# Moving statistics, normalisation and transposes to other places in the engines' programs of an attention and ternary-FFN layer

### What does this kernel compute?

```python
x = x + _layernorm(attn(_layernorm(x), Wq, bq, Wk, bk, Wv, bv, Wo, bo))   # softmax over causal scores
x = x + _layernorm(ffn(_layernorm(x), w_up, w_down))
# ffn:
h = _bitlinear(hidden_states, w_up, bits)      # act_quant(x) @ weight_quant(w).T
h = jnp.square(jax.nn.relu(h))
out = _bitlinear(h, w_down, bits)
# act_quant: scale = 127 / max|x| of the row, round; weight_quant: s = mean|w|, round(w / s) to -1..1
```

### What does the change do?

In the first stage VectorE takes statistics up to three tiles ahead of the copy `y1_out` in place of one (seven tiles ahead of the V copy in place of five), and ScalarE normalises two tiles ahead in place of one (six in place of five). In the O-projection the transposes of a prepared FFN tile, and ScalarE's copies of them, stand after the second tile that follows the preparation, where they stood after the first. No instruction is added or removed; buffers and semaphores are the same.

```diff
 # VectorE, first stage
-        ln1(0)
+        for i in range(3):
+            ln1(i)
         for i in range(4):
-            ln1(i + 1)
             y1_out(i)
+            ln1(i + 3)
         qk0_out(0)
         for t in range(NT):
             if t + 4 < NT:
                 y1_out(t + 4)
-            if t + 5 < NT:
-                ln1(t + 5)
+            if t + 7 < NT:
+                ln1(t + 7)
             v_out(0, t, BANK[4 + t % 2])
 # ScalarE, first stage
         e.wait_ge(const_done, 1)
-        ln1(0)
+        for i in range(2):
+            ln1(i)
         for i in range(4):
-            ln1(i + 1)
             y1_out(i)
+            ln1(i + 2)
         k_out(0, 0, BANK[6])
         for t in range(NT):
             if t + 4 < NT:
                 y1_out(t + 4)
-            if t + 5 < NT:
-                ln1(t + 5)
+            if t + 6 < NT:
+                ln1(t + 6)
 # ScalarE, O-projection
             if i in Q1_AT:
                 q1_rs(Q1_AT.index(i))
-            if i - 1 in Q1_AT:
-                q1_out(Q1_AT.index(i - 1))
+            if i - 2 in Q1_AT:
+                q1_out(Q1_AT.index(i - 2))
 # TensorE, O-projection
-            if i - 1 in Q1_AT:
-                if i - 1 == Q1_AT[0]:
+            if i - 2 in Q1_AT:
+                if i - 2 == Q1_AT[0]:
                     e.wait_ge(sum_read, 4 * H)
-                q1_transposes(Q1_AT.index(i - 1))
+                q1_transposes(Q1_AT.index(i - 2))
```

### What did one profiled run look like?

How to read it: one execution, slowest core, us unless ns; L and a number is a source line. 1 busy time by engine, 2 the same in 40 slices (tenths; PEclk the granted TensorE clock), 3 DMA queues, 4 the chain that set the end, 5 groups by cost and what they waited for, 6 DMA issues and landing times.

```text
span 2442.2 us, 32793 instructions; the slowest of 8 cores (2427.6 to 2442.2 us)
## 1 busy us (share of the span) xinstructions
PE 2266.3 (93%) x11266; PEld 1057.0 (43%) x11266; DVE 1310.8 (54%) x2014; ACT 781.2 (32%) x1009; POOL 168.5 (7%) x304
## 2 busy tenths in 40 slices
PE   3789999989999999988999899999999999999998
PEld 2344444434444444433434344454445444544443
DVE  3535666665656666666336876165427433643513
ACT  4423344434444433444542121142014202421221
POOL 0000000000001000000110001000000000000000
PEclk9899999999999999999999999999999999999999
DMA  8427777773547554577456445213522251224221
GB/s 211 138 52 196 209 219 216 207 224 104 153 142 177 162 140 127 143 192 196 88 168 228 168 147 190 84 56 117 191 69 79 95 189 53 87 102 165 79 70 69
DMA packets 101104, 348.19 MB, mean 143 GB/s; under 512 B 11952, under 2 KB 28368, under 8 KB 94160
## 3 DMA queue, kind: packets, MB, share of 16 engines
q1 hardware_dynamic: 64512, 201.36, 25.9%
q0 software_dynamic: 36432, 144.74, 21.9%
HBM read 329.27 MB, written 50.33 MB: 155 GB/s over the span
## 4 chain that ended last, share of the span: by engine, by line
PE 79%; DVE 6%; DMA 4%; issue 4%; ACT 3%; DVEq 3%; ACTq 0%; POOL 0%; SPq 0%; POOLq 0%
PE psB L936 15%; PE psA L1185 13%; PE psA L1166 11%; PE psB L945 7%; PE psB L1166 7%; PE psA L1132 5%; PE psB L1185 5%; PE psB L1040 4%; PE psB L1043 4%; DMA wbuf<-wffl 3%; PE psA L1010 3%; PE psB L1132 2%; PE psT L1104 2%; PE psB L952 1%; DVE stats L513 1%
## 5 line engine op out<-in xcount | busy, mean ns | idle before, releaser
L822 ACT ACTIVATE pt<-psA,negC 128x1024 bf16<-128x1024 f32 (+1 forms) x320 | 313.8, 982 | 461.0 <-PE psA L1010 460.6
L1185 PE MATMUL psA<-wst,q2fm 128*128 128x512 fp8e4 x1536 | 336.6, 379 | 0.0
L1166 PE MATMUL psA<-wst,q1fm 128*128 128x512 fp8e4 x1280 | 280.2, 379 | 0.0
L936 PE MATMUL psB<-y_fm,wk 128*128 128x512 bf16 x1024 | 242.6, 385 | 16.9 <-DVE vg L525 6.7
L945 PE MATMUL psB<-wv,y_fm 128*128 128x512 bf16 x1024 | 247.0, 389 | 4.0 <-DVE qh L530 4.0
L936 PE MATMUL psB<-y_fm,wq 128*128 128x512 bf16 x1024 | 239.7, 382 | 9.2 <-DVE qh L530 5.3
L1185 PEld LDWEIGHTS psA<-wst,q2fm 128*128 128x128 bf16 x1536 | 149.0, 98 | 175.2
L1040 PE MATMUL psB<-pt,ones_bf 128*128 128x512 bf16 (+3 forms) x640 | 171.3, 350 | 41.0 <-DVE pt L627 32.5
L1166 PEld LDWEIGHTS psA<-wst,q1fm 128*128 128x128 bf16 x1280 | 124.9, 98 | 150.2
L554 DVE TENSOR_REDUCE wst_c<-wbuf 128x1 f32<-128x1024 f32 x128 | 153.0, 1211 | 52.3 <-DMA wbuf<-wffl 52.3
L566 DVE SCALAR_TENSOR_TENSOR tq<-wbuf,th_w,wq_n 128x1024 fp8e4<-128x1024 f32 x128 | 164.4, 1284 | 19.4 <-issue 2.0
(11 more groups left out here) (117 smaller groups left out, 2280.4 us busy)
## 6 DMA issues: line engine op xcount, KB each, us to landing
wbuf<-wffl SPq DMA_DIRECT2D x256, 512.0 KB, 4.8
wst<-t_sp POOLq DMA_DIRECT2D x128, 512.0 KB, 4.5
xt<-x SPq DMA_DIRECT2D x16, 1024.0 KB, 11.7
t_sp<-tq SPq DMA_DIRECT2D x128, 128.0 KB, 2.7
xr<-x POOLq DMA_DIRECT2D x16, 1024.0 KB, 6.8
out<-hb SPq DMA_DIRECT2D x16, 1024.0 KB, 4.5
wk<-wkl POOLq DMA_DIRECT2D x16, 512.0 KB, 8.5
wq<-wql POOLq DMA_DIRECT2D x16, 512.0 KB, 11.9
```

The costliest lines, as they stand in the source:

```text
L822: e.activation(out=p_t[g % 3][:, 0:w], in_=S2[g % 2][:, 0:w], func=ACT.Exp, bias=negC[:, hd:hd + 1], scale=1.0).then_inc(exp_done, 1)
L936: mm = e.matmul(bank, w[:, c * 128:(c + 1) * 128], y1_fm[:, c * S + r * 512:c * S + (r + 1) * 512], start=(c == 0), stop=(c == DC - 1))
L1166: mm = e.matmul(ffn_bank(gu), q1fm[:, c * 512 + t * 128:c * 512 + (t + 1) * 128], wslice(si, c % 8), start=(c == 0), stop=(c == DC - 1))
L1185: mm = e.matmul(ffn_bank(gu), q2fm[c // 16][:, (c % 16) * 512 + t * 128:(c % 16) * 512 + (t + 1) * 128], wslice(si, c % 8), start=(c == 0) ...
```

### What were the times without the change?

| | |
|---|---|
| median of 3 runs (lowest to highest) | 2442.28 us (2438.32 to 2443.72) |
| profiled execution: its own time / span of its slowest core | 2443.74 / 2442.2 us |
| spans of the 8 cores | 2427.6 to 2442.2 us |
| granted TensorE clock, mean over a core | 0.983 to 0.985 |
| TensorE matmul busy | 2266.3 us (93%) |
| VectorE busy | 1310.8 us (54%) |
| ScalarE busy | 781.2 us (32%) |
| GpSimd busy | 168.5 us (7%) |
| chain that ended last | TensorE 79%, VectorE 6%, DMA 4%, issue 4%, ScalarE 3%, VectorE queue 3% |

### What was expected?

The prediction took TensorE, its queue in program order, to set the end. From 2442.3 us it took 26 us for the first stage and 19 us for the O-projection, giving 2397 us, range 2388 to 2410.

### What happened to the run time?

Faster: a run takes 2.6% less time than it did.

The kernel with the change takes 0.9736 of the time before (95% interval 0.9713 to 0.976): of 2442.2 us that leaves about 2378 us, 64 us less (58 to 70). The forecast was 2397 us, in a range of 2388 to 2410. Two of the four timed executions had one die at a lower granted clock; the ratio leaves them out, and the median of all four is 2403.34 us.

A forecast was written before the change was run, and what follows sets the result against it.

The forecast's parts named there:

- the price of the transposes at full clock: First stage: 12 tiles of transposes at 1.87 us each, 22.4 us of the 107.2 us of TensorE work between projection and last V chain.
- VectorE's time for a pair of tiles in the O-projection: O-projection: VectorE becomes the limit at 32.1 us a pair against TensorE's 29.5; 5 to 6 us return as bank waits.
- The subtraction: O-projection: 25.7 us of waits gone, less 5 to 6 us back as waits for a bank, gives about 19 us gained.
- the 25.7 us: O-projection, tiles 7 to 15: 157.7 us taken against 132 needed, the excess all waits for the quantised tile.
- The mechanism of the first stage: First stage: two tiles ahead cuts the loop of waits for the normalised tile; TensorE needs 7 us a tile, 26 us gained.
- Another term: First stage: 2 us left for the rest, taken off the gain.
- The start: First stage: the copy of tile 3 now stands behind the statistics of tile 5, costing 1.5 us.
- The way to a slower kernel: First stage: landings beyond 33 us make VectorE wait, 11 us a tile, O-projection keeps bank waits, 2455 us; slower 0.02.

### Why was the prediction wrong?

The forecast was 2397 us, 45 us less than before: 26 in the first stage and 19 in the O-projection. The traces show 40 and 25.6.

**What made the kernel faster.** In the first stage TensorE's transposes of a tile waited for its normalisation, which came only after the statistics that stood behind the copy of the tile before it, a ring of about 7.9 us through TensorE, VectorE and ScalarE against 4.3 us of matmuls. With the statistics and the normalisation taken ahead, the waits went (27.9 us in nine waits) and with them the lower clock that followed most of them (12 us of busy time); the stage ended at 141.9 us in place of 181.8. In the O-projection TensorE waited four times, 20.7 us in all, for the prepared FFN tile; with a second tile of matmuls to cover the preparation that stretch took 132.2 us in place of 157.7, 17 us of it from less waiting and 8.6 us from a granted clock of 1.00 in place of 0.94. Each part was run alone: the first-stage part gained 36 us (32 to 41), the later transposes in the O-projection 24 us (20 to 29), the whole change 64 us (58 to 70).

**The step that failed: the price of the transposes at full clock.** The forecast took the 16 transposes of a tile at 1.87 us, from a row that stands right behind a wait of TensorE, and counted them so among the work that stays. That was the price at the lower clock of 1.2 GHz, tail included. At the full 2.4 GHz the next group starts after 0.89 us. For the 12 tiles of the first stage each was 0.98 us too dear, 11.8 us of the 19 by which the forecast fell short. Matmuls of 512 columns had been priced at full clock (6.92 us for 32), so the sum mixed the two clocks. The trace of before showed the other price too, 1.06 us with the tail, for the 16 transposes at 52.32 us, which follow matmuls without a wait. Even before the change the twelve groups of that stage took only 14.2 us, start to next start, where the forecast counted 22.4.

**A second term that failed: VectorE's time for a pair of tiles in the O-projection.** The forecast said that waits for the prepared tile would go, that VectorE would become the limit, and that 5 to 6 us would come back as waits for a bank. That mechanism was right: TensorE waited for banks three times, 3.8 us in all, VectorE was busy for 27.9 of every 30 us between 1340 and 1430 us, and the last two waits ended 30.2 us apart (1386.47 and 1416.68 us). But VectorE took 30.2 us for a pair of tiles, 20.6 with preparation and 9.6 without, where the forecast had 32.1, 21.4 and 10.7; the trace of before has 9.6 us too for a tile without preparation. By my estimate that is 1.9 us over three pairs, 5.7 us. The price of the transposes was wrong here as well, four times 0.98 us, but at 1.87 us TensorE's pair would have been 29.5 us, still less than VectorE's 30.2, so most of that time would only have taken the place of waits. The subtraction was off by 1 us: 25.7 less 5 to 6 is 20, not 19. And the 25.7 us were not all waits, as the forecast had it: before, TensorE waited 20.7 us there and ran at a mean granted clock of 0.94.

With the measured terms the same sum comes out: the first stage gains 26 + 11.8 = 37.8 us, and tiles 7 to 15 take 9 x 13.83 + 4 x 0.89 + 3.8 = 131.8 us, a gain of 25.9. 2442.3 - 37.8 - 25.9 is 2378.6 us, within the interval of what was measured (2372 to 2384).

**Why the price doubled.** This was tested, not only read. With 12 matmuls put into each of nine waits of the kernel before, the mean granted clock between 50 us and the end of the stage was 0.99 in place of 0.90, transposes behind the filled waits took 0.89 us to the next start, V chains 3.62 us in place of 5.21, and the stretch from first projection to last V chain took 133.3 us in place of 139.4 with 23 us more work in it. The one group of transposes that still stood behind a wait of 2.27 us took 1.87 us. In the kernel before, the granted clock over the 1.66 us of the transposes at 77.10 us was 0.50, and over those at 52.32 us 1.00. Not every wait was followed by the lower clock: transposes behind waits of 1.26, 1.89 and 0.66 us took 0.89 us. The Trainium skill, page "TensorE: Matmul & The Clock Gate", section "Back-to-back issue gap", puts the gap of an isolated matmul of N columns at N / 1.2 ns cold and N / 2.4 + 2.5 ns warm, 107 and 56 ns at 128 columns, and at about 81 ns in a stream of weight loads and matmuls. The traces agree with the first two, with 1.66 us / 16 = 104 ns and 0.89 us / 16 = 56 ns from start to start, and not with the third, though each transpose here has its own weight load.

**The mechanism of the first stage was right.** The forecast said that the ring through VectorE and ScalarE would be cut and that TensorE would then set the pace: after 44.1 us it waited for no normalised tile. It took 6.2 us a tile (24.7 us for the four tiles from 53.41 to 78.14 us) and not the 7 of the forecast, by the same price of the transposes. VectorE's half matters most: with its statistics alone taken further ahead the stage ended at 153.7 us, a gain of 28 of the 40 us, the rest being nine waits of 1.1 us on a shorter ring through ScalarE. Another term was a little too high: 2 us were set aside for other waits, and none came.

**The start was right.** The forecast said that the copy of tile 3 would stand behind the statistics of tile 5 and cost 1.5 us. The first projection started at 44.1 us in place of 42.5 on the slowest cores, and 1.5 us later in the mean of the eight cores (43.1 against 41.6).

**The way to a slower kernel was not taken.** The forecast named one: VectorE, waiting for an input tile whose load was issued three tiles earlier, would hold up V. For that landings had to stretch beyond 33 us; the load on the chain took 15.8 us, in the crowded start, and TensorE saw nothing of it after the first projection.

**What stays open.** The first K and Q projection takes 10.0 us on the slowest core before and 9.3 after, where 6.9 would do. The excess is in its first 11 to 14 matmuls, which start 0.43 us apart, as matmuls of 512 columns do before the change from 62.3 to 64.4 us at a granted clock of 0.50, and it follows 5.6 and 7.5 us without a matmul. That looks like the same lower clock, but the record's clock reads 1.00 there, so it is not shown. With the first-stage part alone the kernel gained 36 us by its times, and 40 us by the traces of the slowest cores before and after; with the whole change the stage ended 38 us earlier in the mean of the eight cores, and the interval of 32 to 41 us holds all three.

### What carries over to other kernels?

Before a duration is put into the floor of a stage, look at what the engine did just ahead of it: a group that stands behind a wait may be priced at half the clock, and a change that removes the wait can halve it too. Price every term of a floor at the same clock, from a row in an unbroken stretch. A wait can cost more than itself: here 28 us of waits in the first stage came with 12 us of slower matmuls (104.1 us busy between 50 us and the end of the stage before, 92.0 after), so taking work ahead of the ring by one tile on each engine in it paid for both. And when the wait of one engine goes, the pace of the next one is a term of its own: measure it from the start of one tile to the start of the next on that engine.

### What did the runs show of the hardware that was not expected?

Keeping TensorE's clock up with work that is thrown away made the stage shorter: with 23 us of extra matmuls in the waits the stretch was 6.1 us shorter than before on the slowest core, and 3.6 to 7.5 us on the eight. It gave back only half of the 12 us of slower matmuls, because the ring through VectorE and ScalarE stayed at 7.9 us.

A lead of two tiles on VectorE and of one were worth the same on cores 4 to 7 (median 2370.6 and 2371.2 us in the profiled executions), since the earlier start with one tile was lost in 2.3 us of waits for ScalarE's copies ahead of K projections.
